# Sorting fourteen instead of twelve blocks of edges in a four-layer graph network

### What does this kernel compute?

```python
h = jnp.maximum(_layernorm(x), 0.0)              # after layer one
m = jnp.concatenate([h[src], edge_attr_3], axis=1)
tmp = jax.nn.relu(m @ W1 + b1)                   # one row for each edge
h_N = jax.ops.segment_sum(tmp, dst, num_segments=3125)
x = x + jax.nn.relu(jnp.concatenate([h, h_N], axis=1) @ W2)
```

### What does the change do?

Fourteen blocks are sorted instead of twelve. There are then 490 scatters, 714 cells in 90 turns, and 72 groups with 360 gathers. The ranking works on two halves of 7 blocks instead of 6, with rows of the one-hot padded by one element to an even length. The loop of layer two has a step for each turn behind four leading steps, 94 in all; the groups are spread evenly over the steps, so that 22 steps have none. Buffers are moved to make room; these lines are left out.

```diff
-JA, LI = 12, 35
+JA, LI = 14, 35
 HB = JA // 2
 HQ = HB * NB
+HX = HQ + HQ % 2
...
-CELLS = 640
+CELLS = 720
...
-SLOT = tuple(LEAD + n * (STEPS - 1 - LEAD) // (ST - 1) for n in range(ST))
+SLOT = tuple(LEAD + n for n in range(ST))
+SLOTS = LEAD + ST
 TURN_AT = {at: n for n, at in enumerate(SLOT)}
+GROUP_AT = {k * (SLOTS - 1) // (STEPS - 1): k for k in range(STEPS)}
...
-        ohq = early(19090, 2 * HQ * LI // 2, Q).bitcast(F16).rearrange("p (h i x) -> p h i x", h=2, i=LI)
+        ohq = early(19090, HX * LI, Q).bitcast(F16).rearrange("p (h i x) -> p h i x", h=2, i=LI)[:, :, :, 0:HQ]
...
-        cum = area(3656, 2 * HQ * LI // 2, Q).bitcast(F16).rearrange("p (h i x) -> p h i x", h=2, i=LI)
+        cum = area(3310, HX * LI, Q).bitcast(F16).rearrange("p (h i x) -> p h i x", h=2, i=LI)[:, :, :, 0:HQ]
...
@@ VectorE, and in the same way SyncE, ScalarE and TensorE
-            for s in range(STEPS):
-                n = TURN_AT.get(s)
-                group_add(s)
+            for s in range(SLOTS):
+                n, k = TURN_AT.get(s), GROUP_AT.get(s)
+                if k is not None:
+                    group_add(k)
                 if n is not None:
                     turn_rest(n)
-                group_places(s)
-                group_rest(s)
+                if k is not None:
+                    group_places(k)
+                    group_rest(k)
...
-                group_low(s)
-                if s == STEPS - 3:
+                if k is not None:
+                    group_low(k)
+                if k == STEPS - 3:
                     dve.sem_inc(gen_done, 1)
```

More of the change, by code:

```diff
@@ L243, in build @@
         eaw = tail[:, 2 * 5 * LI + MOVES:2 * 5 * LI + MOVES + RING * AHEAD * CS * EX].rearrange("p (m s i f) -> p m s i f", m=RING, s=AHEAD, i=CS)
[L244 to L247, removed]
+        gkey = tail[:, 1656:1656 + 3 * CS].rearrange("p (k i) -> p k i", k=3)
+        identb = tail[:, 1112:1112 + 64].bitcast(BF16)
+        tabd = tail[:, 1048:1048 + 64].bitcast(F16)
+        zeros_m = tail[:, 792:792 + 256].bitcast(BF16)
         ea_rest = tail[:, 1176:1176 + 3 * PACK].rearrange("p (c k) -> p c k", k=3)
@@ L268, in build @@
         zrest = late(0, BLK, P).rearrange("p (j f) -> p j f", j=NB)
[L270 to L282, removed]
-        ohq = early(19090, 2 * HQ * LI // 2, Q).bitcast(F16).rearrange("p (h i x) -> p h i x", h=2, i=LI)
-        dn2 = early(24340, 2 * GE, GR).bitcast(I32)
-        dn2f = early(25620, 2 * GE, GR)
-        junk2 = early(26900, GE, GR).bitcast(BF16)
@@ L287, in build @@
[L287 to L291, removed]
-        src_w = early(1620, MOVES, Q).bitcast(I32)
[L293 to L297, removed]
@@ L298, in build @@
-        recs = early(10640, 5 * MOVES, Q).rearrange("p (x k) -> p x k", k=5)
-        fold = early(6240, LI * 6 * HB, Q).bitcast(F16).rearrange("p (i x) -> p i x", i=LI)
-        half_, t1_, v1_, third_ = (early(12740 + 420 * k, MOVES, Q) for k in range(4))
+        dnat = early(30080, 2 * SE, HR).bitcast(I32).rearrange("p (k e) -> p k e", k=2)
+        snat = early(31104, 2 * SE, HR).bitcast(I32).rearrange("p (k e) -> p k e", k=2)
+        dnf = early(32128, 2 * SE, HR).rearrange("p (k e) -> p k e", k=2)
@@ new lines, in build @@
+        snf = early(33152, 2 * SE, HR).rearrange("p (k e) -> p k e", k=2)
+        qf = early(15400, CS * NS, Q)
+        qi = early(16210, CS * NS, Q).bitcast(I32)
+        rf = early(17020, CS * NS, Q)
+        dstf = early(17830, CS * NS, Q)
+        mnx = early(5060, NS + 1, Q)
+        mxs = early(5264, NS, Q)
+        slack = early(5468, 4 * NS, Q).rearrange("p (k t) -> p k t", k=4)
+        grid = early(6280, NS + 1, Q)
+        based = early(6484, NS + 1, Q)
+        ohq = early(19090, HX * LI, Q).bitcast(F16).rearrange("p (h i x) -> p h i x", h=2, i=LI)[:, :, :, 0:HQ]
@@ new lines, in build @@
+        dn2 = early(25250, 2 * GE, GR).bitcast(I32)
+        dn2f = early(26530, 2 * GE, GR)
+        junk2 = early(27810, GE, GR).bitcast(BF16)
+        tab_j = early(28450, MOVES, Q)
+        tab_a = early(28940, MOVES, Q)
+        tab_d = early(29430, MOVES, Q)
+        tab_q = early(29920, HX // 2, Q).bitcast(F16)[:, 0:HQ]
+        tri = early(30010, 64, Q).bitcast(F16)
+        src_w = early(1620, MOVES, Q).bitcast(I32)
+        dst_w = early(2110, MOVES, Q).bitcast(I32)
+        ea_w = early(2600, 3 * MOVES, Q)
@@ L301, in build @@
+        rank = early(4070, MOVES, Q)
+        own = early(4560, MOVES, Q)
+        sf, df, q_i, q_f, q_r = (early(8540 + 490 * k, MOVES, Q) for k in range(5))
+        recs = early(10990, 5 * MOVES, Q).rearrange("p (x k) -> p x k", k=5)
+        fold = early(6700, LI * 6 * HB, Q).bitcast(F16).rearrange("p (i x) -> p i x", i=LI)
+        half_, t1_, v1_, third_ = (early(13440 + 490 * k, MOVES, Q) for k in range(4))
         cnt = early(35150 + 34, JA, GR)
@@ L306, in build @@
         tab_s = early(38940, JA, GR)
-        tab_m = early(38952, 4, GR)
+        tab_m = early(38955, 4, GR)
         cap = early(38960, 1, Q)
-        cap_row = early(39180, JA - 1, 1)
+        cap_row = early(39210, JA - 1, 1)
         qm = early(38964, MOVES // 2, Q).bitcast(F16).rearrange("p (h i j) -> p h i j", h=2, i=LI)
-        cum = area(3656, 2 * HQ * LI // 2, Q).bitcast(F16).rearrange("p (h i x) -> p h i x", h=2, i=LI)
-        minus = area(8906, 400, Q)
+        cum = area(3310, HX * LI, Q).bitcast(F16).rearrange("p (h i x) -> p h i x", h=2, i=LI)[:, :, :, 0:HQ]
+        minus = early(36100, 400, Q)
         jtab = early(35150, NB - 1, GR)
         dmm = early(35200, 4, HR)
-        diag = early(33720, 4 * HR, HR).rearrange("p (k r) -> p k r", k=4)
+        diag = early(34180, 4 * HR, HR).rearrange("p (k r) -> p k r", k=4)
         srcf = early(35280, CS * NS, Q)
@@ L596, in _ @@
                     loaded += 1
-                if s % BATCH == BATCH - 1 and s // BATCH + BR < NBATCH:
-                    batch_in(s // BATCH + BR)
+                k = GROUP_AT.get(s)
+                if k is not None and k % BATCH == BATCH - 1 and k // BATCH + BR < NBATCH:
+                    batch_in(k // BATCH + BR)
             ends = ctx.enter_context(sp.register("trips_sp"))
@@ L927, in _ @@
                     pack_high(m)
-                group_high(s)
+                if k is not None:
+                    group_high(k)
                 if n is not None:
@@ L932, in _ @@
                     pack_keep_rows(m)
-                group_mid(s)
+                if k is not None:
+                    group_mid(k)
                 for m in starting:
@@ L945, in _ @@
                     turn_high(n + 1)
-                if s + 2 < STEPS:
-                    group_keep(s + 2)
+                if k is not None and k + 2 < STEPS:
+                    group_keep(k + 2)
             ends = ctx.enter_context(act.register("trips_act"))
@@ L1247, in _ @@
             group_turn(1)
-            for s in range(STEPS):
-                if s:
-                    group_sum(s - 1)
+            for s in range(SLOTS):
+                n, k, done_ = TURN_AT.get(s), GROUP_AT.get(s), GROUP_AT.get(s - 1)
+                if done_ is not None:
+                    group_sum(done_)
                 for m in range(PK):
@@ L1258, in _ @@
                         pack_turn(m, 1)
-                if s + 1 < STEPS:
-                    group_ea(s + 1)
+                if k is not None and k + 1 < STEPS:
+                    group_ea(k + 1)
                 if s == SLOT[0] - 1:
                     turn_pre(0)
-                n = TURN_AT.get(s)
                 if n is not None:
@@ L1267, in _ @@
                     turn_sum(n)
-                if s + 2 < STEPS:
-                    group_turn(s + 2)
+                if k is not None and k + 2 < STEPS:
+                    group_turn(k + 2)
             group_sum(STEPS - 1)
```

### What does the profiler show before the change?

The page is one execution under the profiler, slowest core; times in us unless marked ns, Lnnn a source line. Parts: engine busy times, 40 slices in busy tenths (PEclk is TensorE's granted clock), DMA queues, the critical chain, the costliest instruction groups (busy, mean ns, idle before and its releaser), DMA issues. The chain is left out here.

```text
span 1479.1 us, 34144 instructions
## 1 busy us (share of the span) xinstructions
PE 1077.6 (73%) x11785; PEld 855.3 (58%) x11787; DVE 1051.6 (71%) x3854; ACT 688.5 (47%) x1821; POOL 896.8 (61%) x905
## 2 busy tenths in 40 slices
PE   2109999999968958869745776676767576765967
PEld 1106656566648948859624555555556455645967
DVE  4799999999955645633436887878788787845342
ACT  5009999999925616316123443433434343422010
POOL 2118877777777777775047777777777777730000
PEclk9959999999976968959755887877677788856989
DMA  1502222222222400000023332333333243240001
GB/s 42 115 5 22 27 27 28 29 26 27 25 55 49 132 8 8 6 7 3 1 45 68 76 74 60 74 77 67 67 75 70 60 73 74 65 110 10 2 1 23
DMA packets 206007, 67.15 MB, mean 45 GB/s; under 512 B 183017, under 2 KB 188317, under 8 KB 205497
## 3 DMA queue, kind: packets, MB, share of 16 engines
q1 hardware_dynamic: 175449, 47.92, 15.5%
q0 software_dynamic: 27776, 16.30, 8.0%
q10 hardware_dynamic: 2614, 0.75, 0.2%
HBM read 55.15 MB, written 11.79 MB: 45 GB/s over the span
## 5 line engine op out<-in xcount | busy, mean ns | idle before, releaser
L697 POOL DMA_INDIRECT AT<-msgsrc,tail x425 | 416.9, 981 | 193.8 <-issue 128.3
L676 POOL DMA_INDIRECT records_by_cell<-tail x420 | 449.5, 1070 | 127.9 <-issue 127.9
L1107 PE MATMUL psum<-arena,AT 125*128 125x192 bf16 x3125 | 266.3, 250 | 30.4 <-ACTq L394 29.8
L1107 PEld LDWEIGHTS psum<-arena,AT 125*128 125x128 bf16 x3125 | 264.3, 100 | 32.5 <-ACTq L394 30.2
L1469 DVE TENSOR_SCALAR arena<-arena 128x500 bf16<-128x500 f16 x808 | 253.3, 352 | 0.2
L1025 PE MATMUL psum<-arena 128*125 128x500 bf16 x808 | 216.5, 390 | 8.1 <-DVE arena L1471 8.1
L750 ACT ACTIVATE arena<-tabs,arena 128x125 f16<-128x125 f16 x404 | 135.8, 384 | 37.2 <-DVEq L394 37.2
L1222 PE MATMUL psum<-tail,arena 108*128 108x256 bf16 x154 | 36.4, 327 | 137.2 <-issue 125.5
L1025 PEld LDWEIGHTS psum<-arena 128*125 128x125 bf16 x808 | 95.0, 137 | 43.3 <-DVE arena L1471 9.0
L764 ACT CAST AT<-psum 125x500 f32 x202 | 115.2, 570 | 5.2 <-PE psum L1025 3.5
L1471 DVE TENSOR_SCALAR arena<-tabs,arena 128x125 bf16<-128x125 f16 x404 | 115.5, 286 | 0.0
(11 more groups left out here) (325 smaller groups left out, 1865.5 us busy)
## 6 DMA issues: line engine op xcount, KB each, us to landing
AT<-rows_by_cell SPq DMA_DIRECT2D x77, 250.0 KB
AT<-msgsrc,tail POOLq DMA_INDIRECT x430
records_by_cell<-tail POOLq DMA_INDIRECT x420
tail<-in_edge_attr_dram SPq DMA_DIRECT2D x201, 32.0 KB
at_back<-AT SPq DMA_DIRECT2D x1, 3456.2 KB
AT<-at_back SPq DMA_DIRECT2D x1, 3456.2 KB
records_by_cell<-arena SPq DMA_DIRECT2D x1, 1600.0 KB, 6.6
arena<-records_by_cell SPq DMA_DIRECT2D x16, 100.0 KB
```

What stands on the lines that cost most here:

```text
L676: g.indirect_dma_start(recS, bass.IndirectOffsetOnAxis(idxs[:, n:n + 1], 0), recb[:, j % 2, 5 * i:5 * i + 5], None).then_inc(moved[j % 2], 16)
L697: g.indirect_dma_start(msg[:, u, i, :], None, msgsrc, bass.IndirectOffsetOnAxis(srcs[:, k % (BR * BATCH), i:i + 1], 0)).then_inc(gathered[ ...
L1107: last = mm(bank(j % G, 3 * D, Q), at3[:, b, j * P:j * P + Q], zs[:, b, :, :].rearrange("p k f -> p (k f)"), start=(b == 0), stop=(b == NB ...
```

### What were the times without the change?

| what | before |
|---|---|
| time, median of 3 | 1478.92 us |
| profiled execution, its own time | 1480.91 us |
| its span in the profile | 1479.1 us |
| TensorE, VectorE, ScalarE, GpSimd busy | 73%, 71%, 47%, 61% |
| scatters of records (L676) | 420, 449.5 us busy, first start 109.1 us |
| gathers of source rows (L697) | 425, 416.9 us busy |
| VectorE for turns (L1759, L1767, L1772, L1778) | 37.1 + 112.7 + 53.3 + 52.4 us for 77 |
| VectorE for groups (L1795, L1808, L1814, L1820) | 42.4 + 87.9 + 43.8 + 41.0 us for 85 |

### What was expected?

The prediction took GpSimd's gathers to pace layer two, with the vector engine as limit after the change. Its terms, -55 for layer two, +28 for scatters and +8 for ranking, sum to -19: 1460 us, between 1436 and 1487.

### What happened to the run time?

The edit saved 1.1% of the run time.

The changed kernel takes 1462.76 us, the median of four runs between 1457.09 and 1470.02, where the kernel before took 1478.82 us beside it. The ratio is 0.9894, with a 95% interval of 0.9871 to 0.9917: 16 us faster. The profiled execution of the changed kernel is its slowest, 1470.02 us with a span of 1468.3, so the two traces lie only 10.8 us apart.

A forecast was written before the change was run, and what follows sets the result against it.

The forecast's parts named there:

- one term, the scatters: GpSimd at the start of layer two: 70 more scatters add 88 us against about 60 us of slack, moving layer two back 28 us.
- the other two terms: Layer two, forecast to gain 55 us, and the ranking before the windows, forecast to cost 8 us more.
- Layer two, forecast to go from 550 to 495 us: Layer two's stage: 65 fewer gathers on GpSimd, VectorE needing 475 us plus some 20; 55 us gained.
- The new limit: Layer two: the vector engine becomes the limit at 495 us, where GpSimd's remaining 360 gathers need 461 us.
- The 20 us added for the steps with a turn and no group: Layer two: some 20 us for 22 steps where the chain over ScalarE has little to hide behind.
- Scatters, forecast to end 28 us after what else layer two waits for: End of layer one: 70 added scatters at 1.25 us, 88 us, overrun about 60 us of slack by some 28 us.
- The first stage, forecast to cost 8 us: Ranking before the windows: grows by a sixth with odd block widths, 8 us more on 45 us of vector work.
- the strongest way to the other side: Rival: odd widths make ranking cost 20 us and layer two still takes 530 us, giving 1507 us; slower given 0.18.
- Its other half: The rival's layer two: turns and groups tied by their handoffs, still taking 530 us; slower given 0.18.

### Why was the prediction right, and which term was small?

The kernel was forecast at 1460 us and measured at 1462.76; the mechanisms were the ones named, and one term, the scatters, was some 6 us too small on average. With the sizes measured, -57 us for layer two, +34 for the scatters on average and +7 for the first stage, the sum is -16 us, as between the medians; the forecast had -19. That it came within 3 us is in part luck, since the other two terms came out some 3 us better.

**The main cause.** The change trades gathers for scatters on GpSimd. Layer two, held by its gathers, shrank by 57.1 us (560.5 to 503.4 from first gather to end in the two traces), because gathers no longer hold it and VectorE now does, with another limit close behind. Of that, 45.4 us went into a later start: the 70 added scatters run past the end of layer one, and what needs them waits. With those 70 scatters alone left out, the changed kernel took 1433.51 us instead of 1465.63, and layer two started 35.1 us earlier with its length nearly unchanged, 502.0 us for 503.2. Leaving out one gather in five took 81 us from the kernel before and 2 us from the changed one.

**Layer two, forecast to go from 550 to 495 us.** The gain came out right: 560.5 to 503.4, 57 us for a forecast 55. Both ends are 8 to 11 us longer than forecast, and that cancels in the difference. The new limit is also the one named. VectorE is busy 95 us in 100 after the change, and 79 before. That it sets the pace, up to a next limit, was shown by taking work from it: with one gather in five left out as well, 45.6 us less of one-hot building shortened layer two by 20.8 us. That only 20.8 of them came back shows how close another limit stands behind it.

The 495 us themselves are less well founded. They were added up from 3.4 us of VectorE for a turn and 2.35 us for a group. Its groups of instructions in the kernel before give 255.5 us for 77 turns, 3.32 each, and 215.1 us for 85 groups, 2.53 each; 90 turns and 72 groups then need 481 us and not 475. The 20 us added for the steps with a turn and no group were an estimate, and no run measures them alone.

**Scatters, forecast to end 28 us after what else layer two waits for.** This is the term that was mis-sized. In four traces of the changed kernel's code up to that point, layer two resumed 38.9, 36.3, 33.8 and 27.4 us late (its waits of 45.3, 42.7, 40.2 and 33.8 us, less the 6.4 us that it waited anyway), 34.1 on average. The forecast took 1.25 us for each added scatter and 88 us in all, from 136 GpSimd instructions in 170 us of the kernel before. Four of those were no scatters but loads of records, as the groups of GpSimd from 450 to 620 us show (count, busy us, mean ns, idle time before):

```profile
L676 POOL DMA_INDIRECT records_by_cell<-tail x131 | 128.2, 979 | 39.9 <-issue 39.9
L666 POOL DMA_DIRECT2D tail<-records x4 | 2.3, 582 | 0.0
```

So 131 scatters started in the 170 us, one each 1.30 us. From first to last start, 490 scatters took 676.4 us on average of four traces and 420 took 585.0 on average of three: 91 us for the added 70, 3 more than forecast. Most of the other 3 us come from the one trace that the forecast had, where the 420 took 582.4 us. How many scatters get through while VectorE builds the count matrix differs from run to run, and decides how many are left for the end, where they start 1.27 us apart (in the changed kernel's first trace 783.20, 784.47, 785.74).

The windows of scatters alone, in the first 300 us from their start, for the first and for the last of those four traces (length, busy us with the count, granted clock, DMA share, GB/s):

```profile
116.50:416.50 300.00, 236.57 (x197) 0.99 0.27 26
```

```profile
116.50:416.50 300.00, 233.86 (x206) 0.99 0.27 26
```

197 scatters in the first, which resumed at 799.5 us, and 206 in the other, which resumed at 790.3. Nine scatters at 1.27 us are 11 us, and the starts lie 9.2 us apart. The two traces between them, with 202 and 201, resumed at 796.4 and 794.8. In this stretch a scatter took 1.46 to 1.52 us from one to the next. Once the count matrix was done it was 1.30 (220 scatters in the next 286 us of the first trace), and 1.27 at the end. The Trainium skill, in "SBUF — State Buffer" under "Who interferes with whom", states that VectorE in its two-port modes, which tensor_scalar from SBUF to SBUF can enter, holds a port pair that GpSimd needs to write descriptors, and that one of them then blocks. The slower pace fits that: VectorE is busy for 299.7 of the 300 us here, mostly on such operations. But TensorE and ScalarE are busy for 299.2 and 297.9 of them too, and layer two shows less of it: with VectorE 95% busy, on one-hots by tensor_scalar among others, the gathers' median is 952 ns and their longest 1842. No run here took VectorE away from a scatter, so the cause of the slower ones is argued and not shown.

**The first stage, forecast to cost 8 us.** Right: the first scatter starts 7.4 us later and layer one ends 6.6 us later. The fear behind the strongest way to the other side, that odd widths would slow the 16-bit operations of the ranking down to a cost of 20 us, was wrong: the product over padded rows kept its rate, and the comparison lost 0.9 us. Its other half, a layer two of 530 us held by the handoffs between the engines, did not come either.

**The busy share, read with care.** The Trainium skill, in "Perfetto Trace Analysis" under "Identifying the Most-Contended Engine", takes the engine with the highest occupancy as the one to work on. In layer two of the kernel before that was VectorE, with 79 us in 100 against GpSimd's 76; and yet a fifth fewer gathers shortened the stage by 82.4 us. The 0.30 us of issue ahead of each of the 78 gathers count as idle, and with them GpSimd had no time left (76 + 23 us in 100). The measurement decides here; after the change, with VectorE at 95, the rule and the runs agree.

### What carries over to other kernels?

When work moves between two stages on the same engine, price it at both ends: here the scatters were free as long as they landed inside the slack, about 60 us, that they had before layer two could start anyway, and every one beyond it cost about 1.3 us. A stage's gain is the distance to its next limit and not the work taken away, so work out what the second engine needs with its waits left out. And look for work that an engine does in its issue gaps before calling it idle: the share of busy time put VectorE first where GpSimd held the stage.

### What did the runs show that was not expected?

The changed kernel's first four times spread further than those of the kernel before: 1457 to 1470 us, against 1476 to 1480. Its next four lay between 1464 and 1467, so how wide the spread usually is stays open. In four traces the same 490 scatters took 671 to 681 us from first to last start, and in three traces 420 took 582 to 586. In the kernel before, such a spread ended inside the slack; in the changed kernel it moves the start of layer two from 790.3 to 799.5 us. This accounts for the difference between the changed kernel's two profiled runs (3.1 of 3.9 us). The runs at 1457 and 1458 us have no trace, so for them it stays open.
